# A transformer block on Trainium2: the second normalization's turns placed in the last attention rounds, two first-layer tiles in the tail, twelve residual adds on GpSimd

## What was changed

Weight jobs 17 and 18 go from rounds 29 and 30 to 24 and 25, the normalization of the first quarter (Z) from round 30 to 26. The five turns N, with their ScalarE copies, go from the tail to rounds 27 to 31, one each, in a fill bank of PSUM; their low parts are a step of their own (C) a round later. Two first-layer tiles, M0 and M1, stand in the tail, M0 ahead of the last attention output and M1 behind the last X. The addition F of the projection to x runs on GpSimd for the last six token tiles, twelve halves. The turns of the last quarter's attention output use PSUM bank 4 in place of 7.

```diff
--- before.py
+++ after.py
@@ -69,14 +69,15 @@
 ADA_LOADS = {1: (0, 5), 2: (1, 6), 3: (2, 7), 4: (3, 8, 4)}
 ADA_AFTER = {1: "W3", 3: "J0", 4: "J5 J1", 5: "J6 J2", 6: "J7", 7: "J3 J8", 8: "J4", 9: "J9"}
 GATES_BESIDE = {10: 0, 11: 1, 12: 2}
-JOB_AFTER = [8, 12, 13, 14, 15, 16, 18, 29, 30]
-NORM_AFTER = 30
+JOB_AFTER = [8, 12, 13, 14, 15, 16, 18, 24, 25]
+NORM_AFTER = 26
+TURN_AFTER = {27: 0, 28: 1, 29: 2, 30: 3, 31: 4}
 
 BESIDE = ["B2", "Y1", "B3 W1", "", "B4", "L", "B5 L", "L", "B6 L", "L", "Y2", "", "W2", "", "Y3", "", "", ""]
 
 
-TAIL = ("Q32 T31 P0 O30 R0 Q33 P1 O31 F0 Q34 P2 R1 X0 X1 F1 I0 X2 I1 R2 X3 I2 N0 X4 I3 F2 I4 N1 P3 N2 R3 N3 P4 N4 F3 R4 "
-        "P5 F4 R5 M0 P6 F5 R6 F6").split()
+TAIL = ("Q32 T31 P0 O30 R0 Q33 M0 O31 F0 Q34 P1 X0 X1 R1 I0 X2 F1 I1 P2 X3 I2 R2 X4 I3 F2 I4 M1 P3 R3 P4 F3 R4 P5 F4 R5 P6 F5 R6 F6"
+        ).split()
 
 
 def order_of_work():
@@ -104,6 +105,7 @@
     turned, behind, low = [], [], []
     for i in range(last):
         fills = [("U",) + tiles.pop(0) for _ in range(TILES_BESIDE[i])] + [("P",) + halves.pop(0) for _ in range(HALVES_BESIDE[i])]
+        second = [("N", 0, TURN_AFTER[i])] if i in TURN_AFTER else []
         if i in GATES_BESIDE:
             fills.insert(0, ("G", GATES_BESIDE[i], 0))
         here = max(1, len(fills) - 1)
@@ -118,7 +120,7 @@
             "E": [("E", i, 0)],
             "O": [("O", i - 2, 0)] if i >= 2 else [],
             "b": behind, "f": added[0],
-            "u": fills[:1], "h": copies[:here], "g": added[1], "v": fills[1:],
+            "u": fills[:1], "h": copies[:here], "g": added[1], "v": fills[1:] + second,
             "k": low,
             "l": [turns.pop(0)] if turns else [],
             "x": [("X",) + c for c in chunk],
@@ -128,7 +130,7 @@
         for part in ROUND if i < LATE_FROM else LATE_ROUND:
             order += parts[part]
         behind = copies[here:]
-        low = [("I",) + c for c in chunk] + [("K", j, 0) for j in jobs]
+        low = [("I",) + c for c in chunk] + [("K", j, 0) for j in jobs] + [("C",) + at[1:] for at in second]
         job += len(jobs)
         if GQ < i < last and (i - 1) % GQ == 0:
             turned = [((i - 2) // GQ, k) for k in range(KC)]
@@ -422,21 +424,20 @@
 
         def att_bank(c, k):
 
-            return (BANK_L, BANK_S, BANK_S + 1)[k % 3] if c == NQ - 1 else BANK_L
-
-        def second_bank(c, k):
-
-            return BANK_O if c == 0 and k % 2 else BANK_T
-
+            return (BANK_T, BANK_S, BANK_S + 1)[k % 3] if c == NQ - 1 else BANK_L
 
         fill_banks, fill_before, last_use = {}, {}, {}
-        for n, at in enumerate(at for at in order if at[0] in "UPG"):
+        for n, at in enumerate(at for at in order if at[0] in "UPGN"):
             bank = n % 3 if n < ROTATED else min((0, 1), key=lambda k: last_use[k][0])
             fill_banks[at], fill_before[at] = bank, last_use.get(bank, (None, None))[1]
             last_use[bank] = (n, at)
 
         def fill_bank(*at):
             return fill_banks[at]
+
+        def second_bank(c, k):
+
+            return BANK_T if c else fill_bank("N", c, k)
 
         COLUMN_BANKS = (0, 1, BANK_V)
         def send(engine, signals, a, f, chosen):
@@ -673,6 +674,15 @@
                     load(j + 2)
             pool.wait_ge(own_done, len(own_jobs))
             deviations(NQ)
+            for step, a, b in order:
+                if step == "F" and a >= TQ:
+
+                    n = 2 * a + b
+                    cols = slice(b * HALF, (b + 1) * HALF)
+                    if b == 0 and a in (4, 6):
+                        pool.wait_ge(xres_in[a // 2 - 1], 16)
+                    pool.wait_ge(p_gated, n + 1)
+                    pool.tensor_tensor(tok[:, a, cols], tok[:, a, cols], projected[:, :], ALU.add).then_inc(x1_done, 1)
             for c in range(1, NQ):
                 deviations(NQ + c)
 
@@ -987,26 +997,24 @@
                     if n:
                         dve.wait_ge(x1_done, n)
                     dve.tensor_tensor(projected[:, :], ps[:, fill_bank("P", a, b), 0:HALF], gates[:, 0, cols], ALU.mult).then_inc(p_gated, 1)
-                if step == "F":
+                if step == "F" and a < TQ:
 
                     n = 2 * a + b
                     cols = slice(b * HALF, (b + 1) * HALF)
-                    if b == 0 and a in (0, 4, 6):
-                        dve.wait_ge(xres_in[max(0, a // 2 - 1)], 16)
+                    if n == 0:
+                        dve.wait_ge(xres_in[0], 16)
                     dve.wait_ge(p_gated, n + 1)
                     dve.tensor_tensor(tok[:, a, cols], tok[:, a, cols], projected[:, :], ALU.add).then_inc(x1_done, 1)
                     if b == 1:
                         dve.wait_ge(x1_done, n + 1)
-                        if a < TQ:
-
-                            statistics(a)
+                        statistics(a)
                         if a == TQ - 1:
                             means(NQ)
                 if step == "Z":
 
                     dve.wait_ge(s_mm, 3 * GQ)
                     normalize(NQ + a, xn2[:, a % 2], ln2_norm)
-                if step == "N":
+                if step == "C":
                     low(a * KC + b, ln2_high, ln2_part, ln2_low, second_bank(a, b), a, b, SHIFT_MLP)
 
             for c in range(NQ):
@@ -1115,6 +1123,8 @@
                         pe.wait_ge(u_low, t * FT + f + 1)
                     elif before == "G":
                         pe.wait_ge(gates_set, t + 1)
+                    elif before == "N":
+                        pe.wait_ge(ln2_low, f + 1)
                     else:
                         pe.wait_ge(p_gated, 2 * t + f + 1)
                 return fill_bank(*at)
@@ -1145,8 +1155,7 @@
             for step, a, b in order:
                 if step == "M":
 
-                    pe.wait_ge(att_low, NQ * KC)
-                    pe.wait_ge(out_done, GROUPS)
+                    pe.wait_ge(att_low, (NQ - 1) * KC)
                     pe.wait_ge(v_copied, GROUPS)
                     pe.wait_ge(job_done, W2_FIRST - ADA_JOBS)
                     pe.wait_ge(own_done, len(own_jobs))
@@ -1245,8 +1254,10 @@
                     pe.wait_ge(out_done, GQ * (a + 1))
                     if not j:
                         pe.wait_ge(ln1_low, NQ * KC)
-                    elif a < NQ - 1 or b == 0:
+                    elif a < NQ - 1:
                         pe.wait_ge(att_low, j)
+                    elif b == 0:
+                        pe.wait_ge(probs_low, GROUPS)
                     elif b <= 2:
                         pe.wait_ge(exp_done, GROUPS)
                     else:
@@ -1268,13 +1279,10 @@
                     last.then_inc(p_mm, 1)
                 if step == "N":
                     pe.wait_ge(ln2_norm, a + 1)
-                    if b == 0:
-                        pe.wait_ge(probs_low, GROUPS)
-                        pe.wait_ge(out_done, GROUPS)
-                    elif b >= 2:
-                        pe.wait_ge(ln2_low, b - 1)
-                    turn([xn2[:, a % 2, u] for u in range(TQ)], second_bank(a, b), b, ln2_mm)
-
+                    turn([xn2[:, a % 2, u] for u in range(TQ)], next_bank(step, a, b), b, ln2_mm)
+
+            pe.wait_ge(att_low, NQ * KC)
+            pe.wait_ge(out_done, GROUPS)
             for c in range(NQ):
                 for s in range(MF + 2):
                     if s < MF and ("M", c, s) not in order:
```

## What the kernel has to compute

```python
D, H = 576, 16              # x has 8 x 1024 tokens x 576
DH, MLP = 36, 2304
def _modulate(x, shift, scale):
    return x * (1.0 + scale[:, None, :]) + shift[:, None, :]
def _attention(x, qkv_w, qkv_b, proj_w, proj_b):
    qkv = (x @ qkv_w + qkv_b).reshape(n, t, 3, H, DH)
    q, k, v = (qkv[:, :, 0], qkv[:, :, 1], qkv[:, :, 2])
    attn = jnp.einsum('nthd,ntkd->nthk', q * scale, k)   # heads against heads, within one token
    attn = jax.nn.softmax(attn, axis=-1)
    out = jnp.einsum('nthk,ntkd->nthd', attn, v)
    return out.transpose(0, 2, 1, 3).reshape(n, t, d) @ proj_w + proj_b
def _mlp(x, fc1_w, fc1_b, fc2_w, fc2_b):
    return jax.nn.gelu(x @ fc1_w + fc1_b, approximate=False) @ fc2_w + fc2_b
ada = jax.nn.silu(c) @ ada_w + ada_b
shift_msa, scale_msa, gate_msa, shift_mlp, scale_mlp, gate_mlp = jnp.split(ada, 6, axis=1)
x = x + gate_msa[:, None, :] * _attention(_modulate(_layernorm(x), shift_msa, scale_msa), ...)
x = x + gate_mlp[:, None, :] * _mlp(_modulate(_layernorm(x), shift_mlp, scale_mlp), ...)
```

## The kernel as it stood

| | us |
|---|---|
| median of 3 runs | 471.72 |
| lowest, highest | 471.69, 474.67 |
| profiled execution, its own time | 473.31 |
| span of its slowest core (core 5) | 471.8 |
| spans of the 8 cores | 464.5 to 471.8 |
| TensorE busy | 415.9 (88%) |
| VectorE busy | 270.9 (57%) |
| ScalarE busy | 188.8 (40%) |
| GpSimd busy | 98.6 (21%) |

### Profiler output for the unedited kernel

The page is one execution under the profiler, slowest core; times in us unless marked ns, Lnnn a source line. Parts: engine busy times, 40 slices in busy tenths (PEclk is TensorE's granted clock), DMA queues, the critical chain, the costliest instruction groups (busy, mean ns, idle before and its releaser), DMA issues.

```text
span 471.8 us, 11355 instructions; the slowest of 8 cores (464.5 to 471.8 us)
## 1 busy us (share of the span) xinstructions
PE 415.9 (88%) x3848; PEld 354.2 (75%) x3848; DVE 270.9 (57%) x604; ACT 188.8 (40%) x458; POOL 98.6 (21%) x97
## 2 busy tenths in 40 slices
PE   0488999497998799798889999999999999999995
PEld 0467879476797678577678788888888888888884
DVE  1788857588357766969678565644235432342224
ACT  2156367677367567459343433122111221121110
POOL 4515533242028887500000000000000000000000
PEclk9999999879898989989999999999999999999998
DMA  7998589734934998301202122000001000010001
GB/s 189 324 276 159 96 174 245 199 104 118 181 87 111 252 206 203 119 4 27 76 2 57 57 91 75 38 15 2 1 1 51 1 1 1 1 51 1 1 1 51
DMA packets 30962, 43.10 MB, mean 91 GB/s; under 512 B 3783, under 2 KB 20437, under 8 KB 30778
## 3 DMA queue, kind: packets, MB, share of 16 engines
q1 hardware_dynamic: 24987, 23.61, 21.0%
q0 software_dynamic: 2880, 9.74, 8.3%
q10 hardware_dynamic: 3039, 9.02, 6.7%
HBM read 30.28 MB, written 2.36 MB: 69 GB/s over the span
## 4 chain that ended last, share of the span: by engine, by line
PE 68%; DVE 9%; issue 7%; DMA 7%; ACT 5%; POOL 1%; SPq 1%; DVEq 0%; ACTq 0%; POOLq 0%
PE ps L1141 23%; PE ps L1304 22%; PE ps L1176 11%; PE ps L1266 4%; DMA big<-qkv_out 3%; PE ps L1087 2%; DMA stage_gates<-biases 2%; PE ps L1229 1%; DVE qkv_out L914 1%; DMA tok<-L_cond_fc_w 1%; ACT probs L761 1%; ACT probs_h L769 1%; DVE probs_l L960 1%; SPq L449 1%; DVE stats L805 1%
## 5 line engine op out<-in xcount | busy, mean ns | idle before, releaser
L1304 PE MATMUL ps<-big 128*128 128x288 f16 x864 | 116.3, 286 | 0.0
L794 ACT ACTIVATE big<-ps,f_bias 128x256 f32<-128x256 f32 x72 | 34.2, 474 | 166.6 <-PE ps L1141 162.0
L1304 PEld LDWEIGHTS ps<-big 128*128 128x128 f16 x864 | 84.5, 98 | 19.4
L1176 PE MATMUL ps<-xh,big 128*128 128x256 f16 (+1 forms) x504 | 75.8, 286 | 8.4 <-DVE qkv_out L914 7.1
L1023 DVE CAST big<-big 128x256 f16<-128x256 f32 x72 | 21.1, 293 | 100.0 <-ACT big L794 99.8
L1176 PEld LDWEIGHTS ps<-xh,big 128*128 128x128 f16 (+1 forms) x504 | 50.2, 103 | 18.3 <-issue 10.8
L1141 PE MATMUL ps<-xh,w_h 128*128 128x256 f16 x360 | 62.8, 273 | 0.0
L1141 PE MATMUL ps<-xh,w_l 128*128 128x256 f16 x360 | 58.9, 273 | 0.0
L1141 PE MATMUL ps<-xl,w_h 128*128 128x256 f16 x288 | 43.2, 273 | 0.0
L1141 PEld LDWEIGHTS ps<-xh,w_h 128*128 128x128 f16 x360 | 35.2, 98 | 5.8
L914 DVE SCALAR_TENSOR_TENSOR qkv_out<-ps,qkv_out 128x256 f16<-128x256 f32 (+1 forms) x60 | 24.8, 416 | 24.9 <-ACT qkv_out L741 24.7
(11 more groups left out here) (136 smaller groups left out, 651.0 us busy)
## 6 DMA issues: line engine op xcount, KB each, us to landing
big<-qkv_out SPq DMA_DIRECT2D x116, 64.0 KB
stage_gates<-L_cond_fc_w SPq DMA_DIRECT2D x9, 576.0 KB, 4.1
big<-L_cond_qkv_w ACTq DMA_DIRECT2D x7, 640.0 KB, 18.4
tok<-L_cond_fc_w POOLq DMA_DIRECT2D x6, 576.0 KB, 8.6
w_l<-L_cond_ada_w ACTq DMA_DIRECT2D x4, 576.0 KB, 11.4
w_l<-L_cond_ada_w POOLq DMA_DIRECT2D x4, 576.0 KB, 11.4
out<-tok SPq DMA_DIRECT2D x3, 576.0 KB, 2.8
tok<-x_blocks ACTq DMA_DIRECT2D x1, 1152.0 KB, 27.6
```

Of the source, the lines that this page charges most:

```text
L794: act.activation(gelu[:, m % 3, :], ps[:, fc1_bank(m), 0:QT], ACT.Gelu, bias=f_bias[:, m:m + 1], scale=1 / WSCALE).then_inc(gelu_done, 1)
L1176: last = pe.matmul(ps[0:m, bank, 0:QT], wa[:, 0:m], xa[:, quarter(a)], start=(i == 0), stop=(i == PASSES - 1))
L1304: last = pe.matmul(ps[:, 2 * u + k, 0:HALF], ga[:, m % 3, u * P:(u + 1) * P], wa[:, m, k * HALF:(k + 1) * HALF], start=(m == 0 and i == 0) ...
```

## Forecast, written ahead of the run

No engine is full for long in rounds 24 to 31 and the tail, so waits decide; TensorE is full behind them. Gains 2.7 + 1.5 less costs 0.7 and 0.5 give 3.0 us, so 468.7 us, between 465.5 and 471.8 us.

## On the chip

The edit saved 0.5% of the run time.

| | us |
|---|---|
| changed kernel, median of 14 runs | 470.98 |
| kernel before, median of 14 runs beside it | 472.68 |
| ratio to before, 95% interval | 0.995 (0.9926 to 0.9974) |
| the profiled execution's own time; span of its slowest core | 474.73; 473.2 |

By the ratio that is 2.4 us less (0.005 times 472.68), between 1.2 and 3.5 us: a small gain, clear of noise. The ratio leaves out executions that the chip ran in a slower state, so it need not match the medians of all 14 runs, which lie 1.7 us apart.

What follows compares the result with a forecast made beforehand.

Steps and rivals of the forecast that it cites:

- off the path: Twelve adds on GpSimd: 0.6 to 0.7 us each, delaying nothing, as projections come 2 us apart at the closest.
- this very wait of 1.1 us: Last 1.1 of TensorE's 3.9 us of waits on att, counted in the 3.5 us removed by moving jobs and normalization.
- The jobs and the normalization out of the last rounds: Rounds 29 to 31: 3.5 us of waits removed, 2.7 us expected back; rounds 24 to 26 charged 0.7 us.
- slack of 2.7 us: VectorE's spare time in rounds 24 to 26, about 2.7 us, to take two low parts and a normalization for 0.7 us.
- The tiles over the waits in the tail: Tail: M0 and M1 should cover TensorE waits of 0.7, 0.8 and 0.4 us, for a gain of 1.5 us.
- a gain ahead of the two-layer stage arrives at the end nearly unchanged: Time gained or lost before the two-layer stage reaches the end, as TensorE has no idle time there (5.00 us of 5.00).
- The turns in rounds 27 to 31: Rounds 28 to 31: a 0.56 us ScalarE copy and 0.83 us on VectorE each, against a 0.46 us add leaving; 0.5 us charged.
- The case for slower: VectorE stretched beside GpSimd: four rounds lose 1.5 us each, giving 474.7 us; chance 0.07 for slower by over 1%.

## Looking back

### Why the prediction came out right, and which of its steps did not

Forecast were 468.7 us against 471.72 us, 3.0 us less; measured were 470.98 us against 472.68 us, by the ratio of 0.995 2.4 us less. Direction and size held. The terms did not: two overpriced gains and an underpriced cost were balanced by a gain that the forecast left out and by a cost that turned into a gain, and that they met so near the forecast is luck. The terms below are read from the timelines, from the scores of attention round 26 to the end, where the changed kernel takes 265.66 us and the one before 268.19 us (sums of medians over eight cores, one traced execution each).

- **The main cause: the twelve adds on GpSimd.** The forecast set them off only against the new copies and gave them no gain of their own ("off the path"). This is the step that failed. Moved alone into the kernel before, they gained 1.44 us of the 2.53 us, more than any other move did alone; taken alone out of the changed kernel, they cost 1.43 us. An add of 0.46 us, with 0.17 us of waiting for its own result, stood on VectorE right ahead of the reciprocal and the maximum. In round 30, which has no projection to hide it, TensorE waited 1.10 us for what follows; without the add it waited 0.53 us, and the round fell from 3.00 to 2.44 us. The forecast counted this very wait of 1.1 us as one that the weight jobs and the normalization make; with these moved alone it stayed at 1.10 us and the round at 2.99 us. Whether leaving out the 0.17 us wait alone would give part of the gain is open.
- **The jobs and the normalization out of the last rounds**: forecast 2.7 us gained and 0.7 us paid, 2.0 us net. Moved alone, they gained 2.14 us behind the scores of round 31 and 0.01 us in round 30, and paid 1.55 us in rounds 26 to 28, so about 0.6 us net, without what a low part in round 25 may cost. Both terms were mis-sized, the cost by more than double: the "slack of 2.7 us" on VectorE was read from round 25 of a core whose TensorE was granted a clock of 0.68 in that round, which made it 5.3 us long where the others took 3.0 to 3.7 us; and a low part of 1.35 us and the normalization fell into round 27, which grew from 3.74 to 4.68 us. Gains do not add up either: on top of the adds alone the early jobs gave 0.07 us, while in the changed kernel, with turns in the rounds, putting the two jobs back cost 1.74 us, more than putting the adds back. There a low part of a job (1.36 us) and one of a turn (0.48 and 0.35 us) ran one after the other, and TensorE waited 1.7 us. The early jobs gain little by themselves and are needed once the turns stand in the rounds.
- **The tiles over the waits in the tail**: forecast 1.5 us. With the two tiles taken back to the last projections and behind them, two waits of 1.0 us returned in the tail. Against them stand, with the tiles in the tail, a wait of 0.47 us ahead of the first second-layer product and a gap of 0.24 us ahead of the first tile. So the tiles gained 1.26 us there. One of the two waits, ahead of the last attention output, is in no trace of a kernel that has a half tile of the projection there, so the change seems to have opened it itself. They lost 0.80 us in the rest of the kernel (222.51 us with them, 221.71 us without), of which 0.34 us is a wait for the second quarter's normalization; rounds 26 to 30 took 0.08 us less with them. That is 0.54 us net. The sentence that a gain ahead of the two-layer stage arrives at the end nearly unchanged was too broad. The first second-layer product starts only when VectorE has split the first gelu into its high and low part; before the change two tiles ran between the last projection and that point, now one, and the work of VectorE and GpSimd behind the last projection has that much less time.
- **The turns in rounds 27 to 31**: forecast a cost of 0.5 us. With jobs early, adds on GpSimd and tiles late in both, the sum fell from 268.19 us before to 266.68 us with the turns in the tail and to 266.20 us with them in the rounds. The 0.48 us are not the turns' alone: the second kernel also has two half tiles of the projection at later places and another PSUM bank, and 0.20 us of it stand in round 26, which has no turn. In the sum no cost showed.
- **The case for slower**, VectorE stretched beside GpSimd, was real in kind and small in size. The normalization took 1.54 us beside an add instead of 1.06 us, the first gelu's low part 0.91 us instead of 0.43 us. Both stretched operations ran while a GpSimd add did, and GpSimd works 0.8 us in a round of 3.4 us. The adds came 1.7 us apart at the closest, not 2 us, and took 0.8 us each, so GpSimd kept up.

Chained, before to jobs and adds to turns to tiles, the steps are 1.51, 0.48 and 0.54 us, in sum 2.53 us. By whole times the first of them (ratio 0.9951) cannot be told from the whole change (0.995), and the adds alone (0.9981, 0.9951 to 1.001) cannot be told from no gain, so every single move is shown by the timelines alone.

### What to carry to other kernels

Ask of every operation on a half-busy engine what it stands in front of: a 0.46 us add that nobody waits for costs its length, if the next in that queue is on the critical loop and the round is short. Before adding up the gains of moves on one engine, look for the waits that two of them share. Put a wait of TensorE down to the operations that ran on the other engine just before it ended, not to the longest one nearby. Where spans vary more than the effect, cut the timelines at marks and compare the parts core by core.

### What the runs showed of the hardware

An add of 128x288 float32 took GpSimd 0.79 us (0.99 us for the one beside the normalization; its spans are rough in this profile) against 0.46 us on VectorE; the forecast had estimated 0.6 to 0.7 us from a four times larger operation. Where the two engines met, some operations of VectorE took longer. Changed kernel, core 5, VectorE and then GpSimd:

```profile
244.35 0.46 DVE L999 TENSOR_TENSOR projected<-ps,stage_gates 128x288 f32<-128x288 f32 x1 [1.26 <-PE ps L1277]
244.72 0.28 DVE L1031 CAST big<-big 128x256 f16<-128x256 f32 x1
245.11 0.91 DVE L1033 TENSOR_TENSOR big<-big 128x256 f16<-128x256 f32 x1
...
247.60 0.43 DVE L1033 TENSOR_TENSOR big<-big 128x256 f16<-128x256 f32 x1
```

```profile
244.95 0.79 POOL L685 TENSOR_TENSOR tok<-tok,projected 128x288 f32<-128x288 f32 x1 [0.93 <-DVE projected L999]
```

The subtraction at 245.11 us reads two operands of SBUF and ends 0.28 us after GpSimd's add does; alone it takes 0.43 us. At 216.31 us a maximum that reads PSUM ran beside an add and took its usual 0.69 us:

```profile
216.31 0.69 DVE L955 TENSOR_REDUCE negmax<-ps 128x4 f32<-128x512 f32 x1 [0.48 <-PE ps L1222]
```

```profile
215.89 0.80 POOL L685 TENSOR_TENSOR tok<-tok,projected 128x288 f32<-128x288 f32 x1 [2.51 <-DVE projected L999]
```

By the Trainium skill, "SBUF — State Buffer", section "Who interferes with whom", "A DVE instruction with two SBUF inputs contends with a GpSimd instruction that reads SBUF" (DVE is VectorE), while one with at most one input there, outside the two-port modes, does not. The trace agrees with both: 0.91 us against 0.43 us for the subtraction, 0.69 us unchanged for the maximum. The normalization, which reads one tensor of SBUF, was stretched too (1.54 us against 1.06 us); by that rule it would have to run in a two-port mode, which no run here shows. It fits that the adds paid: in these rounds much of what VectorE does reads PSUM, and only a few operations were stretched.
